# Where the head attentions place each batch's layer normalisation

## The diff under test

`between_order` gives one list for all three attentions: batch t (0 to 5) at step t+2 behind tick 1, and the last two at (8, 1) and (8, 3), with the rest at (8, 2). At each place the batch's first stage stands, with the next stages of the batches before it, as until now. In attentions 0 and 3 GpSimd takes its powers at the same places, between its own work in the rounds, and not behind them; in attention 1 it has no rounds and goes on as before.

```diff
         def between_order(n):
 
             last = len(between_stages(n))
-            if n == 1:
-                places = [(6, 0), (6, 1), (6, 2), (6, 3), (7, 0), (7, 2), (8, 1), (8, 3)]
-            else:
-                places = [(6, 3), (7, 0), (7, 1), (7, 2), (7, 3), (8, 0), (8, 1), (8, 3)]
+            places = [(t + 2, 1) for t in range(B - 2)] + [(8, 1), (8, 3)]
             order = [(places[k], stage, k - stage) for k in range(B - 1) for stage in range(last + 1) if k >= stage]
...
-        def between_pool(g, n):
+        def between_pool(g, n, place=None):
             norms = between_stages(n)
...
-            for _, stage, t in between_order(n):
+            for where, stage, t in between_order(n):
+                if place not in (None, where):
+                    continue
                 if n == 1 and (stage, t) == (0, B - 1):
                     split_tokens(g, n, 0)
...
             if n != 1:
-                rounds(g_, m, project, lambda *slot: None)
+                rounds(g_, m, project, lambda *slot: None, extra=lambda *place: between_pool(g_, n, place))
...
-                between_pool(g, n)
+                if n in (1, 2):
+                    between_pool(g, n)
```

## What the kernel has to compute

```python
x = x + tanh(g_xattn[0]) * L0_xattn(layernorm(x), ctx, ...)   # 16 heads of 64, rope, mask
x = x + tanh(g_ffn[0])   * L0_ffn(layernorm(x), ...)
x = x + tanh(g_xattn[1]) * L1_xattn(layernorm(x), ctx, ...)   # 16 heads of 64, normalised output
x = x + tanh(g_ffn[1])   * L1_ffn(layernorm(x), ...)
...                                                           # layer 2: no heads
x = x + tanh(g_xattn[3]) * L3_xattn(layernorm(x), ctx, ...)   # 16 heads of 8, causal mask
x = x + tanh(g_ffn[3])   * L3_ffn(layernorm(x), ...)          # normalises its input once more

def layernorm(x, eps=1e-5):
    m = mean(x, axis=-1); v = var(x, axis=-1)
    return (x - m) / sqrt(v + eps)
# L1_xattn ends: out = relu(out @ w_out1) @ w_out2
#                return (out - mean) * rsqrt(var + 1e-5) * gamma
```

## Baseline

| | |
|---|---|
| median of three runs | 695.56 us (691.77 to 695.58) |
| profiled execution: time, span | 699.03 us, 697.3 us |
| busy: TensorE, VectorE, ScalarE, GpSimd | 88%, 57%, 47%, 24% |
| attention 0, step 5 (97.9 to 112.3 us) | 14.4 us, VectorE busy 12.48 us |
| attention 0, VectorE in one place (127.87 to 128.73 us; its first, 127.87 to 128.48 us) | 0.86 us; 0.61 us |
| attention 3, step 6 (597.7 to 607.0 us) | 9.3 us, VectorE busy 6.03 us, ScalarE busy 8.91 us |
| attention 3, VectorE in one place (612.09 to 613.95 us) | 1.86 us |

### Its profile

The page is one execution under the profiler, slowest core; times in us unless marked ns, Lnnn a source line. Parts: engine busy times, 40 slices in busy tenths (PEclk is TensorE's granted clock), DMA queues, the critical chain, the costliest instruction groups (busy, mean ns, idle before and its releaser), DMA issues.

```text
span 697.3 us, 13353 instructions
## 1 busy us (share of the span) xinstructions
PE 614.7 (88%) x4515; PEld 520.2 (75%) x4515; DVE 396.6 (57%) x1289; ACT 325.9 (47%) x1042; POOL 169.1 (24%) x206
## 2 busy tenths in 40 slices
PE   4789999899989999989999889999999787877486
PEld 4567776679877877677998788999988455556376
DVE  4897888646666766676435644111125567685022
ACT  1277667730035554434343204434432998950264
POOL 6644353100120000113121004112102222144144
PEclk9999999999999999979999867999999999975699
DMA  7300000031099100000117000111000000001552
GB/s 225 82 2 1 2 1 1 1 121 38 9 248 230 33 1 1 1 0 1 32 45 235 1 0 1 32 31 60 30 16 1 1 1 1 1 1 40 137 177 82
DMA packets 33406, 33.58 MB, mean 48 GB/s; under 512 B 8128, under 2 KB 26940, under 8 KB 33349
## 3 DMA queue, kind: packets, MB, share of 16 engines
q1 hardware_dynamic: 31013, 29.17, 15.8%
q10 hardware_dynamic: 1472, 2.10, 0.9%
q0 software_dynamic: 864, 1.59, 0.6%
HBM read 22.54 MB, written 10.76 MB: 48 GB/s over the span
## 4 chain that ended last, share of the span: by engine, by line
PE 61%; DVE 18%; ACT 9%; POOL 4%; DMA 3%; issue 3%; SPq 1%; POOLq 0%; ACTq 0%; DVEq 0%
PE bank L1263 15%; PE bank L752 6%; ACT pr L987 5%; PE bank L790 4%; PE bank L727 4%; PE bank L1243 3%; PE bank L1244 3%; PE bank L1245 3%; PE bank L805 3%; PE bank L798 3%; DVE rope L865 3%; PE bank L635 2%; DVE pr L889 2%; DVE rope L868 2%; PE bank L735 2%
## 5 line engine op out<-in xcount | busy, mean ns | idle before, releaser
L1421 DVE SCALAR_TENSOR_TENSOR x<-bank,r_cb,x 128x128 f32<-128x128 f32 x192 | 54.1, 344 | 110.5 <-PE bank L1263 109.7
L538 POOL TENSOR_TENSOR rstd<-ve,exponent 128x1 f32<-128x1 f32 (+1 forms) x50 | 32.2, 644 | 280.8 <-DVE ve L528 277.9
L987 ACT ACTIVATE pr<-sc,mx 128x77 f32<-128x77 f32 x256 | 88.4, 348 | 23.5 <-DVE mx L909 23.4
L997 ACT ACTIVATE pT<-bank 77x512 f32<-77x512 f32 x96 | 56.2, 585 | 36.3 <-PE bank L798 36.1
L798 PE MATMUL bank<-ident,pr 128*77 128x128 f32 x384 | 61.5, 285 | 7.4 <-DVE pr L889 7.2
L1330 ACT ACTIVATE hT<-bank,spare 128x512 f32<-128x512 f32 x64 | 42.4, 691 | 49.4 <-PE bank L1245 49.4
L798 PEld LDWEIGHTS bank<-ident,pr 128*77 128x77 f32 x384 | 47.4, 154 | 23.3 <-issue 19.5
L1263 PEld LDWEIGHTS bank<-we,hT 128*128 128x128 f32 x512 | 59.6, 192 | 1.7 <-DMA we<-in_L_experts 0.6
L1263 PE MATMUL bank<-we,hT 128*128 128x128 f32 x512 | 60.0, 275 | 0.4 <-DMA we<-in_L_experts 0.4
L1263 PEld LDWEIGHTS bank<-spare,hT 128*128 128x128 f32 x512 | 59.5, 192 | 1.2
L1263 PE MATMUL bank<-spare,hT 128*128 128x128 f32 x512 | 59.5, 275 | 0.0
(11 more groups left out here) (264 smaller groups left out, 1258.2 us busy)
## 6 DMA issues: line engine op xcount, KB each, us to landing
sent<-far SPq DMA_DIRECT2D x1, 8514.0 KB, 40.2
spare<-in_L_experts SPq DMA_DIRECT2D x16, 256.0 KB, 2.9
hT<-in_L_experts SPq DMA_DIRECT2D x15, 256.0 KB, 2.9
we<-in_L_experts SPq DMA_DIRECT2D x24, 128.0 KB, 2.1
wide_weights<-in_L_experts SPq DMA_DIRECT2D x1, 2048.0 KB, 10.1
pairs<-sent SPq DMA_DIRECT2D x8, 129.0 KB, 2.8
wide_weights<-in_L_xattn_w_kv ACTq DMA_DIRECT2D x2, 512.0 KB, 6.1
qT<-sent SPq DMA_DIRECT2D x6, 129.0 KB, 2.7
```

Of the source, the lines that this page charges most:

```text
L987: last = nc.scalar.activation(pr[:, g, i, :], sc[:, g, i, :], ACT.Exp, bias=mx[:, g, i:i + 1], accum_out=total[:, g, i:i + 1])
L997: nc.scalar.activation(pT[g][:, :, :], bank[0:K, :].rearrange("p (h t) -> p h t", h=G), ACT.Copy)\
L1421: last = v.scalar_tensor_tensor(x[:, tile, :], bank[:, t * D:(t + 1) * D], s3["cb"][:, tile, bass.ds(2 * i + j, 1)], x[:, tile, :], ALU.mu ...
```

## Measured

Run time went up by 2.0%.

The changed kernel takes 710.25 us (706.64 to 712.52, 4 runs), against 695.57 us for the kernel before in the same comparison. The ratio is 1.0197, with a 95% interval of 1.0159 to 1.0236: about 2% slower, outside the predicted range. Times are medians over all executions of a kernel; a ratio is worked out from the executions within 1.5% of the kernel's fastest and is not the quotient of two medians.

A forecast was written before the change was run, and what follows sets the result against it. VectorE's room between scores 1 and 2 was taken to decide, with ScalarE's exponentials pacing attention 3. Attentions 0, 1 and 3 gave +2.3, -2.4 and +0.9 us, so +0.8 us on 695.56 us: 696.5 us, range 689 to 704 us.

The forecast's parts named there:

- VectorE has no room in attention 0: Attention 0, steps 2 to 6: the first placement costs 0.61 us, the next four 0.86 us each, about 4.1 us added.
- the third product: Attention 0: TensorE's third score product waits for VectorE's scores of group 2, which follow the rope products without a gap.
- The last steps: End of attention 0: taking the normalisations out of their old places gives 1.8 us back.
- attention 0 at +2.3 us: Attention 0 as a whole: about 4.1 us added by the new places, 1.8 us given back, net +2.3 us.
- the block's length, 0.86 us: Attention 0: cost of each of the four placements after the first, which costs 0.61 us.
- the way to a slower end: Granted clock falls in steps 3 to 6, where TensorE pauses: about 704 us; chance 0.22 of over 1% slower.
- Attention 1, forecast at -2.4 us: Attention 1 as a whole: +4.2 us in steps 3 to 5, -6.6 us in steps 6 and 7, net -2.4 us.
- Steps 3 to 5: Attention 1: 2.24 us block against 0.76 us of VectorE idle; about 1.5 us per full step, +4.2 us together.
- The two crowded steps at the end: Attention 1, steps 6 and 7: from 16.0 and 16.5 us to 13.9 and 12.0 us, -6.6 us.
- Attention 3, forecast at +0.9 us: Attention 3 as a whole: +4.6 us in steps 3 to 6, about 1.8 and 1.9 us saved at the end, net +0.9 us.
- Steps 3, 4 and 6: Attention 3: the 1.86 us block delays ScalarE by 1.0 us in step 3 and 1.2 us in each of steps 4 to 6.
- Step 7: Attention 3: step 7, 11.7 us before, shrinks by about 1.8 us.

## Review

### Why the prediction was wrong

**The main cause.** The change makes the kernel 2% slower because, in the middle steps of attention 0, it puts the normalisations on VectorE ahead of the scores of the third group of heads. TensorE waits until VectorE has read these, and TensorE's clock falls behind the longer wait. Below, "the block" is this normalisation work in one place, and the granted clock is the share of its full clock that TensorE ran at. With attention 0 alone put back to its old places, the kernel takes 698.91 us, 0.9985 of before (0.9936 to 1.0034), against 710.25 us for the change. With the same block moved one tick later in the same steps, behind which VectorE idles, it takes 696.71 us, 0.9972 of before (0.9933 to 1.0011), and the steps keep their 14.4 us although VectorE's busy time in them is just as long. Attention 0 grew by 12.7 us in the trace of the change: about 6.5 us by the block, about 7.4 us by the clock, with about 1.2 us given back in its last two steps.

**Right: VectorE has no room in attention 0.** The prediction said that the block there lengthens each middle step by its own length. It does; with the clock held up by dummy products, step 2 grew by 0.5 us and each of steps 3 to 6 by 1.5 us. The scores that wait are those of the fourth group (the prediction called them the third product). The last steps gave back 1.2 us where 1.8 us had been reckoned.

**The step that failed: attention 0 at +2.3 us, measured +12.7 us.** Two terms of that sum were wrong.

The first was the block's length, 0.86 us as read in the last steps of the kernel before. In its new place it takes 1.51 us. There the normalised write, a `tensor_scalar` on a 128x128 tile, meets GpSimd's sum of the rope products and takes 0.99 us in place of 0.34 us, ending when GpSimd's sum does. With the write moved ahead of the statistics, so that it begins before that sum, it takes 0.32 us and the block 0.84 us. That is 0.65 us in each of four steps, about 2.6 us. The Trainium skill, "SBUF — State Buffer", section "Who interferes with whom", states that a `tensor_scalar` on VectorE can, when its operands allow it, enter a mode that contends with GpSimd for a shared pair of ports, and that the one that issues second "fully blocks". The trace agrees: of the two, the one that began later (97.63 against 97.27 us) ended 0.09 us behind the other's end.

The second was the granted clock. It was named as the way to a slower end, at about 704 us, but left out of the likeliest case. In all of steps 2 to 5, TensorE's first products behind its pause of 1.1 or 2.0 us ran at about half speed; the granted clock of the steps was 0.90, 0.90, 0.90 and 0.82. With dummy products of TensorE filling those pauses, the clock stayed at 1.00 and these four steps took 62.6 us in place of 70.0 us; the kernel took 703.44 us, 1.0100 of before (1.0023 to 1.0177) in place of 1.0197. So TensorE's clock is about half of the loss, although at the moment of the pause TensorE is the one that waits. Behind it TensorE sets the pace: at the end of step 4 VectorE waited 3.58 us for TensorE's output projection, in place of 1.72 us before.

**Attention 1, forecast at -2.4 us, came to +1.6 us in the trace of the change.** Steps 3 to 5 were to grow by 4.2 us and grew by 5.5 us; 1.6 us of step 5's growth came with a clock of 0.90. The two crowded steps at the end did shrink, but to 14.6 and 14.1 us and not to 13.9 and 12.0 us; in the second the clock was 0.88. The direction of each term was right. What failed was the size, and again the clock is in it. In three other traces with these places in attention 1 (with attention 0 put back, with the right number of dummy products, with the write first), step 5 took 15.2 us and step 7 12.5 us, both at a full clock, but step 6 took 16.1 to 16.2 us at 0.89, and the attention 95.7 to 95.8 us, as long as the 95.9 us before. With each step at the full clock, taken from the trace that shows it, the attention would take about 94.2 us (an estimate), 1.6 us less than before; no trace had that.

**Attention 3, forecast at +0.9 us, came to -3.2 us in the trace of the change, but not reliably.** Steps 3, 4 and 6 grew by 0.9 to 1.1 us (1.0 and 1.2 us had been said), which fits the reading that ScalarE waits for VectorE's maximum. Step 5 was to grow by 1.2 us and shrank by 0.2 us: it had taken 10.6 us before and not 9.3 us like its neighbours, and in it one multiplication of VectorE took 2.58 us, while GpSimd did a product of its own, and 0.47 us in the trace of the change. Step 7 shrank by 1.7 us (1.8 us had been said) and step 8 by 4.4 us (1.9 us had been said), both at a full clock in place of 0.85 and 0.62. That clock was luck: in three of the five other traces with these places the clock fell to 0.86 in step 7 and to 0.50 in step 8, step 7 took 11.1 us and the attention 71.3 us, longer than the 70.4 us before. With attention 0 alone put back, attentions 1 and 3 together make no measurable difference (ratio 0.9985).

**Still open.** The 3.5 us by which the tail was shorter, and the 0.8 and 1.8 us between the attentions, were not followed up. They are a part of the difference between two single traces.

### What to carry to other kernels

Off-path work that is moved into a loop must be placed by the wait that ends last inside an iteration: the same normalisations cost attention 0 12.7 us ahead of the scores that TensorE waits for, and nothing that could be measured one tick later. Where such work makes TensorE pause even 1 to 2 us, count a possible half-clock stretch behind the pause beside the pause itself; here it cost about as much as the block (7.4 and 6.5 us). A duration read in a quiet stretch holds in a new place only if the neighbours are the same: look at what GpSimd does at that moment.

### What had not been expected of the hardware

TensorE's granted clock fell from its full to its half level, 2.4 to 1.2 GHz, behind pauses of only 1.1 to 2.0 us, between stretches in which TensorE was busy nearly all the time (13.6 us of a 14.4 us step before). It did not do so each time: with the write first it fell behind a pause of 1.4 us in one step and not behind pauses of the same length in the next two, and in step 6 of the change it stayed full behind 1.88 us. Filling the pause with dummy products kept it up in all four steps. What decides it was not found.

A 128x128 `tensor_scalar` of VectorE took 0.99 us under GpSimd's sum of the rope products and 0.34 us without it, while the statistics of a batch took 0.28 us under that sum and 0.27 us ahead of it.
